# Graph attention with an adjacency prior: two of eight heads transposed on VectorE and regrouped by transfers

## The diff under test

Heads 4 and 5 are no longer transposed by TensorE. VectorE transposes their exponentials in 32x32 blocks (`turn`), four units in a pair, into the staging buffer `turned_probs`, which the two heads share, and 16 transfers for each pair (`regroup`, four calls of four) put the blocks at their partitions in `probs_T[1]`. The matmul with the values reads these two heads through a view with four runs of 32. The units have a new order, in which the turned ones stand at steps 0, 3, 6 and 9; the value matmuls are gathered in steps 12 to 14 and 3 to 5. VectorE copies four halves (steps 12 to 15), ScalarE the other 20. Keys and queries are stored with the depth as the outer index, and are loaded by fewer and larger transfers, of which keys of heads 0 to 3 are one piece. Three buffers that rotate hold the adjacency and, in place, its log. A second x buffer pair lives only in the first stage.

```diff
-LOG_STEPS = (11, 14)
+LOG_NEXT_STEP = 9
+LOG_STEP = 2
+ADJ_SLOTS = 3
...
-K_PART = [0, 1, 0, 1]
-Q_PART = [0, 0, 1, 1]
-HALF = UNITS // QUADS
-PV_STEPS = {1: (0,), 2: (1,), 3: (2,), 4: (3, 4), 5: (5,), 6: (6,), 7: (7,)}
-INV_STEP = 5
-OUT_STEP = 10
-PROJ_STEPS = (6, 8, 15)
+QUARTER = P // 2
+ORDER = ((4, 0), (0, 0), (1, 0), (5, 0), (2, 0), (3, 0), (4, 1), (0, 1),
+         (1, 1), (5, 1), (2, 1), (3, 1), (6, 0), (7, 0), (6, 1), (7, 1))
+TURNED_HEADS = (4, 5)
+TURNED_UNITS = QT * len(TURNED_HEADS)
+EARLY = 6
+QUAD_FIRST = (0, 12)
+QUAD_LAST = (11, 15)
+SECOND_TILE = 6
+PV_PREV = {3: (0, 1, 2, 3), 4: (4, 5), 5: (6, 7)}
+PV_CUR = {12: (0, 1, 2, 3), 13: (4, 5), 14: (6, 7)}
+INV_STEPS = (13, 2)
+NORM_STEPS = (0, 6)
+OUT_STEPS = (8, 10)
+PROJ_STEPS = (0, 6, 9)
 OUTS_PAIR = len(PROJ_STEPS)
-SPLIT_STEP = 3
+SPLIT_STEP = 12
 assert OUTS_PAIR * PPB == OUTS * HALVES
 
+RESID_STEPS = (9, 11)
+STATS_STEPS = (10, 12)
+VECTOR_TAKES_A = (12, 13, 14, 15)
+def unit(j):
+    return ORDER[j]
+def quad_of(j):
+    return ORDER[j][0] // QH
+def turned(j):
+    return unit(j)[0] in TURNED_HEADS
...
+def evacuator(item):
+    return "vector" if item[0] == "a" and item[1] in VECTOR_TAKES_A else "scalar"
...
-        q_stack = [sb(f"q_stack{q}", [P, QH, PAIR], F32R) for q in range(QUADS)]
+        q_early = sb("q_early", [P, EARLY, PAIR], F32R)
+        q_late = sb("q_late", [P, H - EARLY, PAIR], F32R)
...
+        turned_probs = sb("turned_probs", [P, GROUPS, len(TURNED_HEADS), KT, QT, DK])
 
         proj_out = [sb(f"proj_out{s}", [P, 2, TOK], F32R) for s in range(2)]
-        adj_in = [sb(f"adj_in{t}", [P, N]) for t in range(QT)]
-        log_adj = [sb(f"log_adj{t}", [P, N]) for t in range(QT)]
+        adj_log = [sb(f"adj_log{s}", [P, N]) for s in range(ADJ_SLOTS)]
...
+            def load_k(heads, b):
+                first, count = ((0, 4), (4, 2), (6, 2))[heads]
+                rows = (k_dram[first // QH * 2 * P:(first // QH + 1) * 2 * P, b * N:(b + 1) * N]
+                        .rearrange("(p h) t -> p h t", h=QH)[:, first % QH:first % QH + count, :])
+                stack = k_stack[:, first:first + count, :].bitcast(F32)
+                sp.dma_start(stack[0:QUARTER], rows).then_inc(k_loaded[heads], 16)
+                sp.dma_start(stack[QUARTER:QUARTER + DK], rows[DK:2 * DK]).then_inc(k_loaded[heads], 16)
+                sp.dma_start(stack[QUARTER + DK:P], rows[0:DK]).then_inc(k_loaded[heads], 16)
+            def q_rows(quad, g):
+                return (q_dram[quad * 2 * P:(quad + 1) * 2 * P, g * PAIR:(g + 1) * PAIR]
+                        .rearrange("(p h) t -> p h t", h=QH))
+            def load_q_early(g):
+                for half in (slice(0, QUARTER), slice(QUARTER, P)):
+                    sp.dma_start(q_early[half, QH:EARLY, :].bitcast(F32),
+                                 q_rows(1, g)[:, 0:EARLY - QH, :]).then_inc(q_loaded[0], 16)
+                    sp.dma_start(q_early[half, 0:QH, :].bitcast(F32), q_rows(0, g)).then_inc(q_loaded[0], 16)
+            def load_q_late(g):
+                for half in (slice(0, QUARTER), slice(QUARTER, P)):
+                    sp.dma_start(q_late[half].bitcast(F32), q_rows(1, g)[:, EARLY - QH:, :]).then_inc(q_loaded[1], 16)
...
+            def load_adj(n):
+                sp.dma_start(adj_log[n % ADJ_SLOTS][:], adj_rows[n * P:(n + 1) * P, :]).then_inc(adj_loaded[n % ADJ_SLOTS], 16)
+            def regroup(g, i):
+                if i == 0:
+                    if g > 0:
+                        sp.wait_ge(pv_done, QUADS * g)
+                    sp.wait_ge(turned_ready, TURNED_UNITS * (g + 1))
+                placed = probs_T[1][:, 0:len(TURNED_HEADS)].rearrange("p h k q -> p (h k q)").rearrange(
+                    "p (i n) -> p i n", i=GROUPS)
+                for gr in range(GROUPS):
+                    sp.dma_start(placed[gr * DK:(gr + 1) * DK, i, :],
+                                 turned_probs[i * DK:(i + 1) * DK, gr].rearrange("p h k t r -> p (h k t r)")
+                                 ).then_inc(regrouped, 16)
...
+                if g >= 2:
+                    store_out(g - 2)
+                if projecting and i == 0:
+                    sp.wait_ge(x_lo_ready, HALVES * (b + 1) + 1)
+                    load_x(x_raw, b + 1, 1)
+                if i == 2 and b + 2 < B:
+                    sp.wait_ge(x_lo_ready, HALVES * (b + 2))
+                    load_x(x_raw, b + 2, 0)
                 if i == 0 and has_prev:
                     wait_stored(b, (0, 0))
 
                     sp.wait_ge(pv_done, QUADS * g - 1)
                     load_v(0, b)
-                if last_of_batch and has_next:
-                    wait_stored(b, (5, 4))
-                    sp.wait_ge(scores_ready, UNITS * g + 4)
-                    load_k(0, b + 1)
-                if has_next:
-                    sp.wait_ge(scores_ready, UNITS * g + HALF)
-                    load_q(0, g + 1)
-                    if last_of_batch:
-                        load_k(1, b + 1)
-                if not (isinstance(g, int) and g < 2):
-                    store_out(g - 2)
                 if projecting:
                     store_projection(g, b, i, 0)
                 if i == 0 and has_prev:
@@ -356,28 +406,44 @@
                     sp.wait_ge(pv_done, QUADS * g)
                     load_v(1, b)
                 if last_of_batch and has_next:
-                    sp.wait_ge(scores_ready, UNITS * g + 12)
-                    load_k(2, b + 1)
+                    wait_stored(b, (5, 4))
+                    sp.wait_ge(scores_ready, UNITS * g + 10)
+                    load_k(1, b + 1)
+                if has_next:
+                    sp.wait_ge(scores_ready, UNITS * g + QUAD_LAST[0] + 1)
+                    load_q_early(g + 1)
+                    if last_of_batch:
+                        load_k(0, b + 1)
                 if projecting:
                     store_projection(g, b, i, 1)
+                regroup(g, 0)
+                if 2 * g + 3 < QT * PAIRS:
+                    sp.wait_ge(logits_ready, UNITS * g + 14)
+                    load_adj(2 * g + 3)
+                regroup(g, 1)
+                if projecting:
+                    store_projection(g, b, i, 2)
                 if has_prev:
 
                     sp.wait_ge(resid_ready, QT * g)
                 sp.dma_start(x_bo[:], x_rows[bass.ds(g * PAIR, PAIR), :]
                              .rearrange("(s p) d -> p s d", p=P)).then_inc(x_loaded, 16)
+                regroup(g, 2)
                 if has_next:
 
                     sp.wait_ge(scores_ready, UNITS * g + UNITS)
-                    load_q(1, g + 1)
+                    load_q_late(g + 1)
                     if last_of_batch:
-                        load_k(3, b + 1)
-                if projecting or i < PPB - 2:
-                    for t in range(QT):
-                        sp.wait_ge(log_adj_ready, QT * g + QT + t + 1)
-                        load_adj(t, g + 2)
-                if projecting:
-                    store_projection(g, b, i, 2)
+                        load_k(2, b + 1)
+                regroup(g, 3)
+                if 2 * g + 4 < QT * PAIRS:
+                    sp.wait_ge(logits_ready, UNITS * g + UNITS)
+                    load_adj(2 * g + 4)
...
+                if j == 0:
+                    pe.wait_ge(q_loaded[0], 16 * 4 * (g + 1))
+                    pe.wait_ge(k_loaded[1], 16 * 3 * (b + 1))
+                if j == 1:
+                    pe.wait_ge(k_loaded[0], 16 * 3 * (b + 1))
+                if j == QUAD_FIRST[1]:
+                    pe.wait_ge(q_loaded[1], 16 * 2 * (g + 1))
+                    pe.wait_ge(k_loaded[2], 16 * 3 * (b + 1))
...
+                    if quad == 1:
+                        pe.wait_ge(regrouped, REGROUPS * (g + 1))
...
+                    if quad * QH + hh in TURNED_HEADS:
+                        probs = probs_T[quad][:, 0:len(TURNED_HEADS)].rearrange("p h k q -> p (h k q)").rearrange(
+                            "p (i h k t r) -> p h k t i r", i=GROUPS, h=len(TURNED_HEADS), k=KT, t=QT)[:, hh, kt]
+                    else:
+                        probs = probs_T[quad][:, hh, kt, :]
                     mm = nc.tensor.matmul(attn[hh * DK:(hh + 1) * DK, 0:PAIR],
                                           v_sb[:, quad, kt, hh * DK:(hh + 1) * DK],
-                                          probs_T[quad][:, hh, kt, :], start=(kt == 0), stop=(kt == KT - 1))
+                                          probs, start=(kt == 0), stop=(kt == KT - 1))
...
+                    if has_cur and not turned(j):
                         pe.wait_ge(probs_ready, UNITS * g + j + 1)
-                        free(("a", j))
+                        ring_free(g, ("a", j))
                         transposes(g, j, 0)
 
-                    for kt in PV_STEPS.get(j % HALF, ()):
-                        if j < HALF and has_prev:
+                    if has_prev:
+                        for kt in PV_PREV.get(j, ()):
```

(99 more changed lines are left out.)

246 lines of the change are left out of this document (107 added, 139 removed).

## What the kernel has to compute

```python
# x (8, 1024, 256) f32, adj (8, 1024, 1024) f32; H = 8 heads of DK = 32
q = (x @ Wq.T + bq).reshape(b, n, H, DK).transpose(0, 2, 1, 3)
k = (x @ Wk.T + bk).reshape(b, n, H, DK).transpose(0, 2, 1, 3)
v = (x @ Wv.T + bv).reshape(b, n, H, DK).transpose(0, 2, 1, 3)
logits = jnp.einsum('bhqd,bhkd->bhqk', q, k) / np.sqrt(DK)
logits = logits + jnp.log(jnp.clip(adj, 1e-08, None))[:, None, :, :]
attn = jax.nn.softmax(logits, axis=-1)
out = jnp.einsum('bhqk,bhkd->bhqd', attn, v)
out = out.transpose(0, 2, 1, 3).reshape(b, n, d) @ Wo.T + bo
return layer_norm(x + out, gamma, beta)
```

## The kernel as it stood

| what | value |
|---|---|
| time, median of three | 1294.94 us |
| profiled execution, its own time | 1295.61 us |
| its span | 1293.8 us |
| TensorE matmul busy | 1258.2 us (97%) |
| VectorE busy | 1033.0 us (80%) |
| ScalarE busy | 1056.8 us (82%) |
| GpSimd busy | 433.1 us (33%) |
| bytes moved | 177.39 MB, mean 137 GB/s |
| mean granted TensorE clock | 0.991 |

### Its profile

The page is one execution under the profiler, slowest core; times in us unless marked ns, Lnnn a source line. Parts: engine busy times, 40 slices in busy tenths (PEclk is TensorE's granted clock), DMA queues, the critical chain, the costliest instruction groups (busy, mean ns, idle before and its releaser), DMA issues.

```text
span 1293.8 us, 26904 instructions
## 1 busy us (share of the span) xinstructions
PE 1258.2 (97%) x10368; PEld 881.2 (68%) x10368; DVE 1033.0 (80%) x1876; ACT 1056.8 (82%) x1844; POOL 433.1 (33%) x359
## 2 busy tenths in 40 slices
PE   5899999999999999999999999999999999999996
PEld 5667677666767667667676776767677676666663
DVE  4788888888787888878888788888878888788883
ACT  3788888888888888888888888888888888888983
POOL 1223123443233442243442234432334422334424
PEclk9799999999999999999999999999999999999999
DMA  8833384334742367423663327543366333742210
GB/s 269 235 105 116 112 200 155 115 106 146 209 144 82 123 165 201 132 96 110 183 193 123 107 94 203 163 133 118 101 178 188 115 107 117 194 123 81 83 34 25
DMA packets 119741, 177.39 MB, mean 137 GB/s; under 512 B 10560, under 2 KB 82752, under 8 KB 119616
## 3 DMA queue, kind: packets, MB, share of 16 engines
q1 hardware_dynamic: 119616, 175.68, 46.1%
HBM read 126.36 MB, written 49.28 MB: 136 GB/s over the span
## 4 chain that ended last, share of the span: by engine, by line
PE 94%; DVE 2%; DMA 1%; ACT 1%; SPq 1%; POOL 0%; issue 0%; POOLq 0%; ACTq 0%; DVEq 0%
PE ring L495 37%; PE attn L515 22%; PE score L459 18%; PE ring L402 7%; PE ring L534 5%; PE ring L413 3%; PE ring L525 2%; DVE proj_out L724 1%; ACT proj_out L622 1%; PE proj L402 1%; DMA k_stack<-k_parts 1%; DMA k_parts<-k_out 0%; DMA x_raw<-xT 0%; SPq L252 0%; DVE neg_logits L752 0%
## 5 line engine op out<-in xcount | busy, mean ns | idle before, releaser
L495 PE MATMUL ring<-ident,neg_logits 128*128 128x128 f32 x4096 | 627.0, 277 | 5.8 <-DVE proj_out L724 4.6
L752 DVE CUSTOM_DVE_ANT_0 neg_logits<-score,log_adj 128x1024 f32<-128x1024 f32 x512 | 620.6, 1214 | 10.0 <-PE score L459 8.9
L639 ACT ACTIVATE neg_logits<-neg_logits,neg_max 128x1024 f32<-128x1024 f32 x512 | 591.8, 1156 | 36.4 <-DVE neg_max L752 28.4
L495 PEld LDWEIGHTS ring<-ident,neg_logits 128*128 128x128 f32 x4096 | 483.7, 141 | 202.2 <-issue 70.8
L690 ACT COPY probs_T<-ring 128x512 f32<-128x512 f32 x608 | 344.7, 585 | 116.3 <-PE ring L495 108.6
L807 DVE COPY probs_T<-ring 128x512 f32<-128x512 f32 x416 | 287.3, 691 | 160.5 <-PE ring L495 152.2
L459 PE MATMUL score<-k_stack,q_stack 128*128 128x512 f32 x1024 | 366.4, 439 | 10.1 <-DMA q_stack<-q_parts 8.3
L515 PE MATMUL attn<-probs_T,v_sb 128*32 128x256 f32 x4096 | 312.9, 389 | 0.7 <-ACT probs_T L690 0.7
L853 POOL TENSOR_SCALAR adj_in<-adj_in 128x1024 f32<-128x1024 f32 x64 | 177.2, 2783 | 42.3 <-DMA adj_in<-adj 42.3
L892 POOL TENSOR_TENSOR x_bo<-x_bo,bo_row 128x512 f32<-128x512 f32 x32 | 41.0, 1280 | 411.7 <-DMA x_bo<-x 411.7
L459 PEld LDWEIGHTS score<-k_stack,q_stack 128*128 128x128 f32 x1024 | 155.7, 192 | 13.2 <-issue 8.9
(11 more groups left out here) (56 smaller groups left out, 757.7 us busy)
## 6 DMA issues: line engine op xcount, KB each, us to landing
adj_in<-adj SPq DMA_DIRECT2D x64, 512.0 KB, 4.5
k_stack<-k_parts SPq DMA_DIRECT2D x128, 256.0 KB, 5.1
q_stack<-q_parts SPq DMA_DIRECT2D x256, 128.0 KB, 2.9
k_parts<-proj_out SPq DMA_DIRECT2D x28, 512.0 KB, 2.7
q_parts<-proj_out SPq DMA_DIRECT2D x28, 512.0 KB, 2.7
x_raw<-xT SPq DMA_DIRECT2D x16, 512.0 KB, 4.2
x_bo<-x SPq DMA_DIRECT2D x32, 256.0 KB, 2.9
out<-normed SPq DMA_DIRECT2D x32, 256.0 KB, 2.9
```

What stands on the lines that cost most here:

```text
L495: mm = nc.tensor.transpose(bank[:, k * P:(k + 1) * P], neg_logits[j % LSLOTS][:, kt * P:(kt + 1) * P], ident[:])
L639: nc.scalar.activation(neg_logits[j % LSLOTS][:], neg_logits[j % LSLOTS][:], ACT.Exp, bias=neg_max[j % LSLOTS][:], scale=-1.0, accum_out=r ...
L752: nc.vector.tensor_tensor_reduce(neg_logits[j % LSLOTS][:], score[j % 2][:], log_adj[t][:], -1.0, NEVER, ALU.add, ALU.min, neg_max[j % LSL ...
```

## On the chip

The edit cost 20.4% of the run time.

The changed kernel took 1560.32 us, the median of four runs (1554.77 to 1563.35), against 1295.72 us before; the ratio is 1.204, with a 95% interval of 1.200 to 1.207. The profiled execution has a span of 1552.9 us.

What follows compares the result with a forecast made beforehand. The prediction took TensorE as the bound, busy 597.38 of 600 us, and summed 1295 - 120 (transposes) + 25 (uneven steps) + 10 (batch entry changes) = 1210 us, likeliest 1208, between 1172 and 1250.

Steps and rivals of the forecast that it cites:

- TensorE is the bound: All 32 pairs: 1024 transposes of 117 ns leave TensorE's path, 120 us, 3.7 us per pair, leaving it 35.0.
- VectorE stays near 31 us and ScalarE near 33 us per pair: Work moved within each pair: VectorE stays near 31 us, below TensorE; ScalarE goes from 32.5 to about 33 us.
- Uneven steps: Steps 3 to 14 of a pair, heavy for ScalarE or TensorE by turns: about 0.8 us per pair given back, 25 us.
- The seven changes of batch entry: Keys, queries and regrouping asked for at once shortly before the first scores: 1 to 3 us each, some 10 us.
- the 310 that the forecast used: DMA queues: full queues moved 310 GB/s, so on average there was room for the regrouping's 67 MB more.
- A few us at the start: Start of the kernel: a few us allowed beside the batch entry changes, with no number of its own.
- Only with over 4 us of waiting per pair does it end slower: Every pair: staging buffer or GpSimd's clip and widening late, TensorE waits over 4 us, ending at 1310 us; slower 0.10.
- 0.10: Whole kernel: the chance the prediction gave to a slower result, beside 0.88 for faster.

## Review

### Why the prediction was wrong

The prediction was 1208 us, faster; the kernel took 1560.32 us, slower by a fifth. The main cause is that the new schedule holds two kinds of buffer too long, and TensorE, which was busy for 597 of 600 us before, waits for them. The banks of the ring that hold a projection are drained one step after they are filled; with each drained in the step that fills it, and nothing else changed, the kernel took 1449.87 us, 110 us less. The staging buffer of the regrouping comes free late at the changes of batch entry; with the 16 transfers made in the first pair only, which leaves out part of the computation, it took 1461.28 us, 99 us less. With both it took 1357.96 us, so together they are 202 of the 265 us that the change lost. A third cost lay behind them: with GpSimd's layer norm moved behind its other work of a pair as well, the kernel took 1296.89 us, another 61 us less.

**TensorE is the bound, and 1024 transposes at 117 ns on its path give 120 us, 3.7 us a pair down to 35.0.** The size was right, but only where nothing else stood in the way. With the three costs taken away TensorE was busy for 1146 instead of 1258 us, and ordinary pairs took 35.3 us (median; mean 36.7), against 39.5 before. The three last pairs, which have no projections, took 37.5 us there, against 34.9 before: they gained nothing. In the changed kernel the gain did not show at all, since its TensorE was busy 465 of 600 us in the middle instead of 597. A sum over the bounding engine stops being a forecast when another wait takes its place.

**VectorE stays near 31 us and ScalarE near 33 us per pair.** Right: the block transpose took 1238 ns, and over 32 pairs the two engines were busy for 1004 and 1070 us, 31.4 and 33.4 us for each.

**Uneven steps are worth 0.8 us per pair, 25 us, with three banks that let one engine lag the other by hardly two units.** This is the step that failed most. I weighed busy times of the engines step by step, but not how long each bank is held. The new schedule fills a bank with a projection at one step and lets ScalarE and VectorE drain it one step later, after that step's exponential and logits; with three banks TensorE wants it back before. In one ordinary pair it waited 2.5, 1.8 and 2.0 us for such banks, in the whole run 121.5 us at one line, and after the first of these waits it worked for over 5 us at 1.2 GHz (32 matmuls in 3.10 instead of 1.93 us). Draining in the same step took those waits down to 9 us and the kernel down by 110 us; of its pairs, the ordinary ones fell from 44.1 to 40.0 us. The diff shows it in one condition, `j - 1 in PROJ_STEPS`, where `j in PROJ_STEPS` stood, and in the residual, which is taken one step after its output projection; the two were undone together. The prediction read neither. In a kernel with the new order in which TensorE transposed all heads, the same edit was worth 452 us (1837 against 1384 us).

**The seven changes of batch entry cost 1 to 3 us each, some 10 us in all.** Right place, wrong size: a pair there took 58.5 us, 14 us more than the 44.1 of the other pairs, where before the change it had been no longer than they. The forecast counted 2 MB of keys; 4 MB were asked for within 24 us, beside queries and the regrouping. The DMA engines were full at 210 to 291 GB/s, not at the 310 that the forecast used, and VectorE waited up to 14.6 us for a staging buffer that has no second copy. The mean share of the queues, 46.1% before and 56.9% after, said nothing on this. With either the keys or the regrouping taken out the long pairs shrank to 44 or 46 us and the kernel to 1456 or 1461 us.

**A few us at the start.** The first transposes began at 57.05 us, where they had begun at 39.31: 18 us, and no run took them away.

**Only with over 4 us of waiting per pair does it end slower, for the staging buffer or for GpSimd's later clip and widening.** Both named waits were real, 0.10 was too little for them, and the third, for the banks, was not named. GpSimd's order had no term in the sum. Layer norm, 2.8 us of clip and 1.3 us of `x_bo` now stand between the statistics at step 13 and the widened sums that TensorE needs at step 2, and all of these lengths could be read before the change. In the changed kernel TensorE waited for these sums 10.0 us in all, behind its waits for the banks, and GpSimd had 3% of the chain; once the larger waits were gone it was 49.5 us and 18%, and with the layer norm last 1.0 us and 1%, for 61 us.

What is not settled: with all three taken away the kernel takes 1297 us, no better than before, not 1208. Of these 89 us some 17 lie at the start (first transposes at 56.4 us) and some 60 at the changes of batch entry, where seven pairs still take 43.8 us and the ordinary ones 35.3. About half of that is TensorE's own wait for keys (its eight waits have 38.6 us, 8.3 of them at the start; before the change it was one of 0.4 us), and a key transfer of 512 KB took 12.4 us to land, where one of 256 KB had taken 5.1:

```profile
PE score L532 <- DMA k_stack<-k_parts: 38.6, 8, 8.3
```

The larger key pieces asked for later are the likeliest reason, but no run put the old loads back. Nor was it tried what the regrouping, in every pair of 35 us, would cost; with the banks drained in the same step and the regrouping kept VectorE waited for it 27 times, 109 us in all. So no run shows a complete kernel that is faster than the one before. Whether gathering the value matmuls costs anything was not separated from GpSimd's order. Each of these kernels was measured once, and the layer norm was moved only on top of the other two edits.

### What to carry to other kernels

When work is taken off the bounding engine, the gain is there only as long as nothing else is held longer. Before summing durations, list for every ring bank and staging buffer the step in which it is filled, the step in which it is drained, and the step in which it is wanted again. Read a lightly loaded engine by the order of its queue and the deadline of each result, not by its busy share. For transfers, add up the bytes between the moment of asking and the deadline at the busiest place, since a mean share hides that place.

### What the runs showed of the hardware

- Issuing one transfer from SyncE took about 0.6 us here (the median of the regrouping's 512 issues is 591 ns), so that the 16 of a pair hold its queue for about 10 us.
- Full queues had no one rate. In 5 us windows in which the DMA engines were busy for 97% and more, after the first 50 us, the kernel before moved 221 to 310 GB/s, without any regrouping, and the changed one 209 to 336. The 310 that the forecast took from one window was the top of the range.
- Short idle stretches can cost twice. With idle stretches of 1.0 us before 515.64 and 2.5 us before 518.91, TensorE's granted clock was 0.50 (1.2 GHz) from 518 to 524 us, and later stretches of the same pair (1.8 us before 535.79, 2.0 us before 543.46) were followed by no fall. The mean granted clock fell from 0.991 to 0.902; in the kernel with all three costs taken away it was 0.962.
